# Cross-attention and a ternary feed-forward layer on one core: the third batch's projection and scores placed before the first hidden layer, and the first batch's output matmuls taken over blocks of w2

## The edit

TensorE now does batch 2's projection before the last tile of batch 1's attention, and all four tiles of batch 2's scores (each in a bank of its own) before the hidden layer of batch 0, which then runs through. The output of batch 0 takes the 16 blocks of `w2` as its outer loop and accumulates four tiles in four banks (`first_output`). GpSimd takes the power of the second half of x2 and normalises its tiles 2 and 3 ahead of rounding the weights; VectorE's `normalise_x2` is gone. Four more warm-up matmuls stand behind the transposes at the start. The orders on ScalarE and VectorE follow. Three places where only the bank's name changes (`exps`, `maximum`, `result`) are left out here.

```diff
...
+WARM_UP_2 = 4
...
         def qk_bank(b, s):
-            return ps_t[s] if b == 1 else ps_e[s]
+            return ps_t[s] if b in (1, EARLY) else ps_e[s]
+        def scores_bank(b, t):
+            return ps_e[t] if b <= EARLY else ps_e[t % 2]
...
         LAST_BANKS = (ps_e[3], ps_e[0])
-        def y_bank(t):
-            return ps_e[2 + t % 2]
+        def y_bank(b, t):
+            return ps_e[t] if b == 0 else ps_e[2 + t % 2]
...
                                             ALU.add).then_inc(scaled, 1)
-                    if m == 0 and c == 0:
-                        inverse_std(slice(2, NT), var_eps2, rstd2, ln2_step, 1, rstd2_done)
...
             layernorm2(0, range(0, 2), 0)
+            layernorm2(0, range(2, NT), 1)
...
         def _(pe):
+            def warm_up(times):
+                for _ in range(times):
+                    nc.tensor.matmul(ps_e[0][:], gT_lo[:, 0, 0:P], gT_lo[:, 0], start=True, stop=True)
...
                     free(t)
-                    nc.tensor.matmul(attn_bank(b, t)[:], qkT[:, 0, t * P:(t + 1) * P], qkT[:, 1], start=True,
+                    nc.tensor.matmul(scores_bank(b, t)[:], qkT[:, 0, t * P:(t + 1) * P], qkT[:, 1], start=True,
...
                     if b == 0 and g == 0 and t == 3:
-                        pe.wait_ge(total_read, W1 + 1)
+                        pe.wait_ge(total_read, W2 + 1)
...
                     mm.then_inc(hidden_ready, 1)
+            def first_output():
+                for k in range(NF):
+                    if k % 2 == 0:
+                        pe.wait_ge(w2T_here[k // 2], 16)
+                    pe.wait_ge(bank_read[k % 4], n_hidden(0, k // 4) + 1)
+                    for t in range(NT):
+                        if k == 0:
+                            pe.wait_ge(exp_done, NT * EARLY + t + 1)
+                        for part in (gT_hi, gT_lo):
+                            mm = nc.tensor.matmul(y_bank(0, t)[:], part[:, k, t * P:(t + 1) * P], w2T[:, k],
+                                                  start=(k == 0 and part is gT_hi), stop=(k == NF - 1 and part is gT_lo))
+                        if k == NF - 1:
+                            mm.then_inc(y_ready, 1)
             def output(b, t):
-                if b == 0 and t == 0:
-                    pe.wait_ge(x2_done, 2 * NT)
-                elif b == 0 and t == 1:
-                    pe.wait_ge(total_read, W2 + 1)
-                else:
-                    pe.wait_ge(y_done, NT * b + t - 1)
+                pe.wait_ge(y_done, NT * b + t - 1)
                 for k in range(NF):
-                    if b == 0 and t == 0 and k % 2 == 0:
-                        pe.wait_ge(w2T_here[k // 2], 16)
                     if t == 0:
                         pe.wait_ge(bank_read[k % 4], n_hidden(b, k // 4) + 1)
                     for part in (gT_hi, gT_lo):
-                        mm = nc.tensor.matmul(y_bank(t)[:], part[:, k, t * P:(t + 1) * P], w2T[:, k],
+                        mm = nc.tensor.matmul(y_bank(b, t)[:], part[:, k, t * P:(t + 1) * P], w2T[:, k],
...
             pe.wait_ge(zeros_done, 1)
-            for _ in range(WARM_UP):
-                nc.tensor.matmul(ps_e[0][:], gT_lo[:, 0, 0:P], gT_lo[:, 0], start=True, stop=True)
+            warm_up(WARM_UP)
...
             nc.tensor.transpose(ps_e[3][:, 0:NF], b1_rows[:], ident[0:NF, 0:NF]).then_inc(b1T_ready, 1)
+            warm_up(WARM_UP_2)
...
             total(W1, ps_t[3])
-            attend(1, lambda t: pe.wait_ge(x2_done, t + 1), range(NT))
-            hidden(0, 0)
-            pe.wait_ge(x2_done, 2 * NT)
-            total(W2, ps_e[3])
-            hidden(0, 1)
-            hidden(0, 2)
-            project(2, lambda k: pe.wait_ge(x2_done, NT + k + 1))
-            hidden(0, 3)
+            attend(1, lambda t: pe.wait_ge(x2_done, t + 1), range(3))
+            project(2, lambda s: pe.wait_ge(bank_read[s], N_PROBS1 + 1))
+            attend(1, lambda t: pe.wait_ge(x2_done, t + 1), [3])
+            pe.wait_ge(total_read, W1 + 1)
+            total(W2, ps_t[3])
+            scores(2, range(NT), lambda t: pe.wait_ge(x2_done, NT + t + 1))
...
                 def free(t):
-                    if t < 2:
+                    if b == EARLY and t < 2:
+                        pe.wait_ge(y_done, t + 1)
+                    elif t < 2:
                         pe.wait_ge(exp_done, NT * b + t + 3)
                     else:
                         pe.wait_ge(x2_done, NT * b + t - 1)
                 return free
-            scores(2, (0, 1), scores_free(2))
-            output(0, 0)
-            scores(2, (2, 3), scores_free(2))
-            output(0, 1)
-            output(0, 2)
-            output(0, 3)
+            for g in range(GROUPS):
+                hidden(0, g)
+            first_output()
...
             high_x2(0, (2, 3))
-            sum_abs(1, range(3, NCH))
+            sum_abs(1, range(3, 7))
+            copy_qk(2)
+            sum_abs(1, (7,))
+            exps(2)
             act.wait_ge(h_scale_done, 1)
-            gelus(0, 0)
-            gelus(0, 1)
-            gelus(0, 2)
-            copy_qk(2)
-            gelus(0, 3)
-            exps(2, (0, 1))
-            exps(2, (2, 3))
+            for g in range(GROUPS):
+                gelus(0, g)
...
                 scaled_moments(c, mv2, var_eps2, neg_mean2, ln2_step)
-            def normalise_x2(tiles):
-                dve.wait_ge(rstd2_done, 2)
-                for t in tiles:
-                    nc.vector.tensor_scalar(x2n[:, t], x_sb[:, 0, t], neg_mean2[:, t:t + 1], rstd2[:, t:t + 1],
-                                            ALU.add, ALU.mult).then_inc(x2n_done, 1)
...
             low_x2(0, (0, 1))
-            normalise_x2((2, 3))
+            turn_ctx(2)
+            residual(1, 0)
+            low_x2(0, (2, 3))
             quantise(0, 0)
-            low_x2(0, (2, 3))
-            residual(1, 0)
             residual(1, 1)
-            turn_ctx(2)
             quantise(0, 1)
             residual(1, 2)
             quantise(0, 2)
-            moments2(1, 0)
+            abs_rows(W2)
             residual(1, 3)
             quantise(0, 3)
+            maximum(2, 0)
+            maximum(2, 1)
+            quantiser_scale(W2, ps_t[3])
+            maximum(2, 2)
+            maximum(2, 3)
+            quantise(0, 4)
+            for t in range(NT):
+                inverse(2, t)
+            quantise(0, 5)
+            moments2(1, 0)
             moments2(1, 1)
-            abs_rows(W2)
-            quantise(0, 4)
+            quantise(0, 6)
             low_gelus(0, (0, 1))
-            quantise(0, 5)
+            quantise(0, 7)
             low_gelus(0, (2, 3))
-            quantiser_scale(W2, ps_e[3])
-            quantise(0, 6)
             low_gelus(0, (4, 5))
-            quantise(0, 7)
...
             quantise(1, 4)
+            low_gelus(0, (12, 13))
             quantise(1, 5)
             quantise(1, 6)
-            low_gelus(0, (12, 13))
+            low_gelus(0, (14, 15))
             quantise(1, 7)
-            low_gelus(0, (14, 15))
-            maximum(2, 0)
-            maximum(2, 1)
             moments2(1, 2)
             moments2(1, 3)
             aggregate2(1)
-            inverse(2, 0)
-            inverse(2, 1)
             moments(2)
-            result(0, 0)
-            maximum(2, 2)
-            maximum(2, 3)
-            inverse(2, 2)
-            inverse(2, 3)
             turn_ctx(3)
             low_x2(1)
-            result(0, 1)
             low_xn(2)
             low_probs(2)
-            result(0, 2)
-            result(0, 3)
+            for t in range(NT):
+                result(0, t)
```

More of the change, by code:

```diff
@@ L639, in exps @@
                     act.wait_ge(max_done, NT * b + t + 1)
-                    nc.scalar.activation(probs[:, t], attn_bank(b, t)[:], ACT.Exp, bias=row_max[:, t:t + 1],
+                    nc.scalar.activation(probs[:, t], scores_bank(b, t)[:], ACT.Exp, bias=row_max[:, t:t + 1],
                                          accum_out=row_sum[:, t:t + 1]).then_inc(exp_done, 1)
@@ L795, in maximum @@
                 dve.wait_ge(scores_ready, NT * b + t + 1)
-                nc.vector.tensor_reduce(row_max[:, t:t + 1], attn_bank(b, t)[:], AX.X, ALU.max,
+                nc.vector.tensor_reduce(row_max[:, t:t + 1], scores_bank(b, t)[:], AX.X, ALU.max,
                                         negate=True).then_inc(max_done, 1)
@@ L904, in result @@
                 dve.wait_ge(b2_added, NT * b + t + 1)
-                nc.vector.scalar_tensor_tensor(out=x_sb[:, b, t], in0=y_bank(t)[:],
+                nc.vector.scalar_tensor_tensor(out=x_sb[:, b, t], in0=y_bank(b, t)[:],
                                                scalar=h_unscale[:, 0:1], in1=x_sb[:, b, t],
```

## The computation

```python
def xattn(teacher_logits, teacher_features, Wq, bq, Wk, bk):
    query = einsum('bnc,dc->bnd', teacher_features, Wq) + bq
    key = einsum('bnc,dc->bnd', teacher_features, Wk) + bk
    attention = softmax(einsum('bnd,bmd->bnm', query, key), axis=-1)
    return einsum('bln,bmn->blm', teacher_logits, attention)

def ffn(x, w1, b1, w2, b2):        # bit_quant: clip(round(w / mean|w|), -1, 1)
    h = gelu(einsum('bsd,fd->bsf', x, bit_quant(w1)) + b1, approximate=False)
    return einsum('bsf,df->bsd', h, bit_quant(w2)) + b2

x = x + xattn(layernorm(x), ctx, Wq, bq, Wk, bk)
x = x + ffn(layernorm(x), w1, b1, w2, b2)
```

## Where the time went without the edit

| what | value |
|---|---|
| time, median of 3 | 322.23 us (321.73 to 323.47) |
| profiled execution: its own time, its span | 322.82 us, 321.0 us |
| TensorE (PE) busy | 307.2 us, 96% of the span |
| VectorE (DVE) busy | 161.7 us, 50% |
| ScalarE (ACT) busy | 145.9 us, 45% |
| GpSimd (POOL) busy | 106.4 us, 33% |
| share of the chain that ended last: PE, DMA, DVE | 89%, 4%, 4% |

### Profiler output for the unedited kernel

The page is one execution under the profiler, slowest core; times in us unless marked ns, Lnnn a source line. Parts: engine busy times, 40 slices in busy tenths (PEclk is TensorE's granted clock), DMA queues, the critical chain, the costliest instruction groups (busy, mean ns, idle before and its releaser), DMA issues.

```text
span 321.0 us, 3668 instructions
## 1 busy us (share of the span) xinstructions
PE 307.2 (96%) x1397; PEld 144.7 (45%) x1397; DVE 161.7 (50%) x297; ACT 145.9 (45%) x255; POOL 106.4 (33%) x109
## 2 busy tenths in 40 slices
PE   6999995797999999999999999999999999999996
PEld 2465542243444444444444444444444444444455
DVE  2688879545949893563533722533533103342111
ACT  2189978277462920555274340565260006673000
POOL 0276249929975990000270470000280000000000
PEclk9799999599999999999999999999999999999999
DMA  8999997716660499000003766000006210000001
GB/s 205 266 390 417 275 299 147 132 33 131 133 131 0 80 177 248 20 2 0 0 0 67 139 124 196 2 0 0 2 4 118 77 43 23 0 2 0 33 36 64
DMA packets 66706, 32.24 MB, mean 100 GB/s; under 512 B 59504, under 2 KB 60032, under 8 KB 66176
## 3 DMA queue, kind: packets, MB, share of 16 engines
q1 hardware_dynamic: 66368, 31.73, 39.5%
q10 hardware_dynamic: 320, 0.27, 0.3%
HBM read 15.21 MB, written 4.19 MB: 60 GB/s over the span
## 4 chain that ended last, share of the span: by engine, by line
PE 89%; DMA 4%; DVE 4%; SPq 1%; POOL 1%; ACT 1%; issue 0%; DVEq 0%
PE ps_t L505 33%; PE ps_e L522 32%; PE ps_e L488 10%; PE ps_e L437 4%; PE ps_e L429 4%; PE ps_e L529 2%; DMA x2T<-gT_lo 2%; DMA ctx_sb<-in_ctx 1%; PE ps_t L461 1%; PE ps_t L429 1%; DMA w1T<-w_raw 1%; DVE w_raw L893 1%; DVE x2n L843 1%; DVE gT_lo L899 1%; POOL w_raw L389 1%; PE ps_t L448 1%
## 5 line engine op out<-in xcount | busy, mean ns | idle before, releaser
L505 PE MATMUL ps_t<-x2T,w1T 128*128 128x512 f16 x512 | 114.9, 385 | 7.5 <-DMA x2T<-gT_lo 5.9
L522 PE MATMUL ps_e<-w_raw,gT_lo 128*128 128x512 f16 x240 | 91.1, 380 | 0.0
L522 PE MATMUL ps_e<-w_raw,gT_hi 128*128 128x512 f16 x240 | 91.0, 379 | 0.0
L696 ACT ACTIVATE ps_t<-ps_t,b_col 128x512 f32<-128x512 f32 x64 | 42.4, 663 | 103.8 <-PE ps_t L505 103.8
L505 PEld LDWEIGHTS ps_t<-x2T,w1T 128*128 128x128 f16 x512 | 50.4, 99 | 70.3 <-DMA x2T<-gT_lo 6.3
L899 DVE SCALAR_TENSOR_TENSOR gT_lo<-ps_t,h_scale,gT_hi 128x512 f16<-128x512 f32 x64 | 45.0, 745 | 70.8 <-ACT gT_hi L701 70.8
L345 POOL TENSOR_TENSOR rstd<-var_eps,minus_half 128x4 f32<-128x4 f32 (+1 forms) x9 | 8.5, 946 | 102.4 <-DVE neg_mean L805 102.4
L905 DVE SCALAR_TENSOR_TENSOR x_sb<-ps_e,h_unscale,x_sb 128x512 f32<-128x512 f32 x15 | 11.2, 749 | 58.1 <-PE ps_e L522 58.1
L701 ACT ACTIVATE gT_hi<-ps_t,h_scale 128x512 f16<-128x512 f32 x64 | 40.2, 684 | 0.0
L522 PEld LDWEIGHTS ps_e<-w_raw,gT_lo 128*128 128x128 f16 x240 | 23.5, 98 | 29.4 <-issue 1.7
L522 PEld LDWEIGHTS ps_e<-w_raw,gT_hi 128*128 128x128 f16 x240 | 23.4, 98 | 29.0 <-issue 1.2
(11 more groups left out here) (86 smaller groups left out, 259.5 us busy)
## 6 DMA issues: line engine op xcount, KB each, us to landing
w_raw<-in_L_ffn_w SPq DMA_DIRECT2D x8, 1024.0 KB, 14.6
x_sb<-in_x SPq DMA_DIRECT2D x4, 1024.0 KB, 7.4
out<-x_sb SPq DMA_DIRECT2D x15, 256.0 KB, 2.5
ctx_sb<-in_ctx SPq DMA_DIRECT2D x16, 128.0 KB, 3.9
b_sb<-in_L_ffn_b SPq DMA_DIRECT2D x1, 256.0 KB, 7.3
w_raw<-w_raw SPq DMA_TRANSPOSE x16, 3.8
out<-x_sb SPq DMA_DIRECT2D x2, 128.0 KB, 1.7
x2n<-in_L_xattn_Wq ACTq DMA_DIRECT2D x1, 128.0 KB, 3.1
```

What stands on the lines that cost most here:

```text
L505: mm = nc.tensor.matmul(ps_t[t][:], w1T[:, k, j], x2T[:, b % 2, v, :, j], start=(v == 0 and j == 0), stop=(v == 1 and j == ND - 1))
L522: mm = nc.tensor.matmul(y_bank(t)[:], part[:, k, t * P:(t + 1) * P], w2T[:, k], start=(k == 0 and part is gT_hi), stop=(k == NF - 1 and pa ...
L696: nc.scalar.activation(ps_t[t][:], ps_t[t][:], ACT.Gelu, scale=1.0 / LN_SCALE, bias=b1_col[:, k:k + 1]).then_inc(gelu_done, 1)
```

## Measured

Change in run time: -3.3%.

The changed kernel took 312.42 us in the median of four runs (312.06 to 312.61) beside 322.85 us for the kernel before (the three runs of the table above and a fourth of 324.19 us), a ratio of 0.9674 with a 95% interval of 0.9632 to 0.9716. Run twice more beside the experiments it took 312.06 us (ratio 0.9653, 0.9605 to 0.9701) and 312.27 us (0.9665, 0.9619 to 0.9712). Every ratio and interval is taken over the runs in the chip's fast state and not from the two medians, so it can differ a little from their quotient.

A forecast was written before the change was run, and what follows sets the result against it. The prediction took the matmul engine (TensorE) to bound the kernel. From 322.2 us it subtracted 9.9 (5.9 + 2.4 + 1.6) and 0.5 and added 0.8, giving 312.6 us, range 310.0 to 317.0.

The forecast's parts named there:

- TensorE's 5.9 us of standing still are filled: Ahead of batch 0's hidden layer: 6.9 us of moved batch 2 projection and scores cover the 5.9 us wait for x2.
- The clock no longer falls, 2.4 us: First 32 matmuls of the first hidden layer: without the gap they take 6.91 us instead of 9.34, saving 2.4.
- The wait of 1.6 us behind VectorE's low halves goes: First hidden layer: VectorE quantises most of w1 before the low halves and output needs w2 piecewise, saving 1.6 us.
- GpSimd takes the power for x2's second half before it rounds the weights, so that x2 lands in time: Before the first hidden layer: transposed x2 lands a microsecond or two before the matmuls ask; GpSimd also normalises tiles 2, 3.
- Output over blocks of w2: Batch 0's output: needs w2 only piecewise, which with VectorE's new order should remove the 1.6 us wait.
- 0.5 us for the four warm-up matmuls: First projection: 5.38 us could shorten towards 3.43, but VectorE and ScalarE bound the softmax behind it; 0.5 us counted.
- 0.8 us of new short waits, since VectorE's order is tight: VectorE's order, now tight between maxima, quantising and low halves: 0.8 us added to the time for new short waits.

## Looking back

### Why the prediction was right

The main cause: TensorE bounds the kernel, and the change put 6.9 us of matmuls that had to be done anyway into a 5.9 us gap ahead of the first hidden layer. The moved projection and scores, with the orders of VectorE and ScalarE that go with them but without the three other parts, took the kernel from 322.89 to 315.03 us; the whole change came to 312.06 to 312.42 us in three series, and 312.6 was forecast.

- *TensorE's 5.9 us of standing still are filled.* Right. In the trace of the changed kernel TensorE works without a break from 13.7 us on, and the hidden layer begins at 59.32 us right behind the scores.
- *The clock no longer falls, 2.4 us.* Right. With the gap filled by matmuls of no use the first 32 matmuls of the layer took 6.91 us instead of 9.34 and the kernel 321.31 us instead of 322.89 (2.1 us by the ratio, 0.9 to 3.3), at a granted clock of 1.00 (2.4 GHz) instead of 0.50.
- *The wait of 1.6 us behind VectorE's low halves goes.* Right in size, and half right in its reason. Clipping one piece of w2 two low halves later did away with it in the kernel before (321.32 against 322.89 us): VectorE had stood in front of that piece, waiting for w1's transposes. In the changed kernel w1's last piece is clipped at 66.65 us instead of 74.02, so VectorE no longer stands there; this reading rests on the rows, since the new order was not run without the move. w2's block order has no part in it: with the output taken tile by tile, the hidden layer ran without a wait too.
- *GpSimd takes the power for x2's second half before it rounds the weights, so that x2 lands in time.* The step that failed, though no term of the sum hung on it. x2 landed 3.3 us before the hidden layer began, where a microsecond or two was estimated. With the power put back behind the first rounding, alone or together with the other parts, TensorE never waited for x2, which still landed 2.5 us ahead. What the earlier power buys is that ScalarE gets on sooner to the row sums of w2: with it put back alone, the kernel took 313.48 us instead of 312.06, ScalarE stood 2.2 us before x2's high halves, and the small matmul that adds up w2's row sums waited 1.1 us.
- *Output over blocks of w2.* It got no price of its own. Taken tile by tile, the first tile waits 1.2 us for the last pieces of w2, and the kernel takes 313.10 us instead of 312.06. In the kernel before, taken tile by tile too, there was no such wait; the hidden layer now ends sooner, at 86.95 us, before w2 is complete.
- *0.5 us for the four warm-up matmuls.* About right: the changed kernel took 0.7 us more without them, the kernel before 0.9 us less with them alone; neither is clear of the spread.
- *0.8 us of new short waits, since VectorE's order is tight.* Wrong in its reason. There was no wait in the hidden layer. Two of the three traces of the changed kernel show one of 0.8 us near 41 us, for w1's row sums, but the kernel before shows the same 0.8 us with the warm-up matmuls alone: it is TensorE arriving sooner, not the new order.

The terms came out, by rows and runs, at 9.9 + 0.7 us against a measured 10.4 to 11.1. That 312.6 came so near is partly luck: the sum began at 322.2 us where the kernel before took 322.85 to 323.15 beside the changed one, and it put the gain at 9.6 us, 0.8 to 1.5 too little; the two errors nearly cancel. The sum of terms held since each was a wait or a slow stretch of the one engine that was busy for the rest, and behind 42 us no other engine became the bound in the changed kernel's traces. Up to there two of the three traces of the changed kernel run over x's load, VectorE and ScalarE.

### What to carry to other kernels

Where one engine is busy all along, look for its few waits, and for work of its own that depends on nothing in the gap; that is worth the gap, and its slow clock afterwards as well (here 5.9 and 2.4 us). After such a move, look at what the earlier end asks for sooner: here 2.4 us of the gain hung on two small matters, a sum and the last pieces of a weight. And put matmuls of no use directly into an idle stretch rather than behind another load, since a late load then delays them too.

### What the runs showed of the hardware

How long the first projection takes hangs on the idle time before it. Without the four extra matmuls it took 5.21 to 5.38 us in three traces where the context landed at 6.4 to 6.6 us, and 6.47 and 6.63 us where it landed at 7.5 and 8.1; with them, directly in front of the idle time, it took 3.67 to 3.69 us with landings anywhere between 6.4 and 7.9. Where the idle time came ahead of them, in the run with the first loads shared out over two queues, it took 5.18. Without them a late landing was thus paid for twice. That fits the spread, though it need not be all of it: 55 runs of the kernel before lay between 320.87 and 325.88 us, 16 of the changed kernel between 311.17 and 313.01.

The granted clock can't be read at the very start: it stands at 1.00 from 2 to 5.4 us in the trace before, while ten f16 128x512 warm-up matmuls take 4.21 us, 0.42 each, twice the 0.216 of an undisturbed one (6.91 us over 32).

How soon a transposed piece lands was not the same in all traces. x2's last piece took 4.9 to 5.0 us from its issue in the three traces in which TensorE stood idle for it, and 3.2 to 3.4 in the ten others, the one with the gap filled among them. So some 1.6 of the 5.9 us of the gap may be this slower landing; no run shows what makes it.
